# Norm matmuls of two neighbouring banks as two 64-row matmuls, one in each half of the array

### What is the reference?

```
h = max(layernorm(x), 0)
z = leaky_relu(D (A @ (D h)) @ W1 + b1, 0.1)          # D: 1 / sqrt(row sums of A)
sq = sum(z * z, axis=-1)
d2 = max(sq[:, None] + sq[None, :] - 2 * (z @ z.T), 0)
S = exp(-sqrt(d2 + 1e-10) / 2)                        # kept for the 4 nearest of each row only
A2 = S + A
out = x + D2 (A2 @ (D2 h)) @ W2 + b2                  # D2: the same of A2
```

### What was edited?

The norm matmul of a bank, over all 128 rows of the array, becomes one over 64 rows: the first bank of a pair takes the lower half and the second bank the upper half. Each half therefore needs its own high and low parts. VectorE writes the low part in partitions 32 to 63 and 96 to 127, in two operations of 32 partitions in place of one of 64, and `pick` has ones in rows 0, 32, 64 and 96.

```diff
+HALF_ARRAY = P // 2
+LOW_ROW = P // 4
...
                 pe.wait_ge(pair_free, (i * K + k) * PAIRS + (q + 1))
-                parts = ((pick[:, :], z_norm), (z_hi_now[:, k, :], z_hi), (z_hi_now[:, k, :], z_lo), (z_lo_now[:, k, :], z_hi))
+                for b in range(2):
+                    half_rows = slice(b * HALF_ARRAY, (b + 1) * HALF_ARRAY)
+                    nc.tensor.matmul(psum[:, BANK_PAIRS + 2 * (q % 2) + b, :], pick[half_rows, :], cols(z_norm, 2 * q + b)[half_rows],
+                                     start=True, stop=False)
+                parts = ((z_hi_now[:, k, :], z_hi), (z_hi_now[:, k, :], z_lo), (z_lo_now[:, k, :], z_hi))
                 for m, (lhs, rhs) in enumerate(parts):
                     for b in range(2):
                         last = nc.tensor.matmul(psum[:, BANK_PAIRS + 2 * (q % 2) + b, :], lhs, cols(rhs, 2 * q + b),
-                                                start=(m == 0), stop=(m == len(parts) - 1))
+                                                start=False, stop=(m == len(parts) - 1))
...
                     dve.wait_ge(q_split, c + 1)
-                    low = cols(z_norm, c)[P // 2:P]
-                    nc.vector.scalar_tensor_tensor(out=low, in0=ps_q[P // 2:P], scalar=-0.5, in1=low.bitcast(F32),
-                                                   op0=ALU.mult, op1=ALU.subtract).then_inc(q_done, 1)
+                    for at in (LOW_ROW, HALF_ARRAY + LOW_ROW):
+                        low = cols(z_norm, c)[at:at + LOW_ROW]
+                        last = nc.vector.scalar_tensor_tensor(out=low, in0=ps_q[at:at + LOW_ROW], scalar=-0.5, in1=low.bitcast(F32),
+                                                              op0=ALU.mult, op1=ALU.subtract)
+                    last.then_inc(q_done, 1)
...
-            nc.gpsimd.memset(pick[0:1, :].bitcast(F32), 1.0)
-            pool.drain()
-            nc.gpsimd.memset(pick[P // 2:P // 2 + 1, :].bitcast(F32), 1.0)
-            pool.drain()
+            for at in range(0, P, LOW_ROW):
+                nc.gpsimd.memset(pick[at:at + 1, :].bitcast(F32), 1.0)
+                pool.drain()
```

### What does the profiler show before the change?

How to read it: one execution, slowest core, us unless ns; L and a number is a source line. 1 busy time by engine, 2 the same in 40 slices (tenths; PEclk the granted TensorE clock), 3 DMA queues, 4 the chain that set the end, 5 groups by cost and what they waited for, 6 DMA issues and landing times.

```text
span 1045.5 us, 11309 instructions
## 1 busy us (share of the span) xinstructions
PE 913.2 (87%) x3315; PEld 611.6 (58%) x3315; DVE 810.2 (77%) x737; ACT 556.8 (53%) x609; POOL 302.7 (29%) x283
## 2 busy tenths in 40 slices
PE   6999999998899999998899999999987766865562
PEld 3444444445677777776666767767653544654452
DVE  7999999999788888848999889898892354654452
ACT  2100000004577777769888788787851454563551
POOL 2100000000120000000231321322314788887883
PEclk9999999999999999999999999999999896888886
DMA  9777777778788888850013534444348875776541
GB/s 333 274 293 282 278 284 277 287 282 330 284 337 333 333 333 335 321 182 0 1 30 71 100 77 83 91 80 90 78 100 206 310 273 185 262 260 228 170 174 46
DMA packets 51353, 216.80 MB, mean 207 GB/s; under 512 B 5888, under 2 KB 14976, under 8 KB 29824
## 3 DMA queue, kind: packets, MB, share of 16 engines
q1 hardware_dynamic: 41216, 203.44, 57.6%
q0 software_dynamic: 4736, 10.49, 3.1%
q10 hardware_dynamic: 5376, 2.56, 0.9%
HBM read 212.27 MB, written 4.19 MB: 207 GB/s over the span
## 4 chain that ended last, share of the span: by engine, by line
PE 35%; issue 28%; POOL 18%; DVE 10%; DVEq 4%; ACT 3%; DMA 1%; POOLq 1%; ACTq 0%; SPq 0%
PE psum L463 17%; POOL gathered L1095 17%; PE psum L361 6%; PE psum L487 6%; PE psum L365 4%; DVE a_lo L862 3%; DVE idx L923 2%; DVEq L922 2%; DVE top L921 2%; ACT a_hi L571 1%; DVEq L926 1%; DMA x_sb<-in_x 1%; PE psum L400 1%; ACT rows L618 1%; DMA scaled_features<-feat_now 0%
## 5 line engine op out<-in xcount | busy, mean ns | idle before, releaser
L862 DVE TENSOR_TENSOR a_lo<-ring,a_hi 128x2048 fp32r<-128x2048 f32 x104 | 237.3, 2290 | 144.0 <-ACT a_hi L571 144.0
L571 ACT ACTIVATE a_hi<-ring 128x2048 fp32r<-128x2048 f32 x104 | 198.7, 1918 | 106.5 <-PE psum L365 75.7
L343 PE MATMUL psum<-ring,feat_a 128*128 128x512 f32 x512 | 224.7, 597 | 0.0
L1095 POOL DMA_INDIRECT gathered<-scaled_features,idx_now x128 | 183.6, 1435 | 44.2 <-issue 37.6
L618 ACT ACTIVATE rows<-psum,sq_col 128x1024 f32<-128x1024 f32 x128 | 138.7, 1109 | 50.6 <-PE psum L463 45.9
L343 PEld LDWEIGHTS psum<-ring,feat_a 128*128 128x128 f32 x512 | 97.1, 192 | 116.9 <-issue 116.9
L921 DVE MAX8 top<-rows 128x8 f32<-128x4096 f32 x32 | 141.6, 4425 | 24.5 <-ACT rows L650 23.8
L923 DVE FIND_INDEX8 idx<-top,rows 128x8 uint32<-128x4096 f32 x32 | 141.4, 4419 | 0.3 <-issue 0.3
L361 PE MATMUL psum<-a_hi,feat_c_hi 128*128 128x512 f32 x160 | 75.4, 471 | 69.3 <-ACT a_hi L571 69.3
L766 DVE TENSOR_TENSOR acc<-acc,ring 128x2048 f32<-128x2048 f32 x56 | 128.7, 2298 | 5.7 <-issue 1.1
L650 ACT ACTIVATE rows<-rows 128x2048 f32<-128x2048 f32 x64 | 122.7, 1918 | 6.2 <-DVE z_norm L887 0.9
(11 more groups left out here) (105 smaller groups left out, 1036.6 us busy)
## 6 DMA issues: line engine op xcount, KB each, us to landing
ring<-in_at SPq DMA_DIRECT2D x168, 1024.0 KB, 4.9
ring<-in_at SPq DMA_DIRECT2D x28, 768.0 KB, 6.6
last_tiles<-in_at SPq DMA_DIRECT2D x4, 768.0 KB, 11.5
x_sb<-in_x SPq DMA_DIRECT2D x8, 256.0 KB, 8.8
scaled_features<-feat_now POOLq DMA_DIRECT2D x8, 256.0 KB, 3.7
gathered<-scaled_features,idx_now POOLq DMA_INDIRECT x128, 4.0
out<-out_sb ACTq DMA_DIRECT2D x8, 256.0 KB, 2.8
b_row<-in_b ACTq DMA_DIRECT2D x3, 64.0 KB, 7.5
```

Source lines behind the costliest of these rows:

```text
L343: last = nc.tensor.matmul(psum[:, bank, :], feat_a[:, t, :], ring[:, g % SLOTS, k, :], start=(t == 0), stop=(t == TILES - 1))
L571: nc.scalar.activation(a_parts[0][:, g % 2], ring[:, g % SLOTS], ACT.Copy).then_inc(hi_ready, 1)
L862: nc.vector.tensor_tensor(a_parts[1][:, g % 2], ring[:, g % SLOTS], a_parts[0][:, g % 2].bitcast(F32), ALU.subtract).then_inc(dve_groups, 1)
L1095: nc.gpsimd.indirect_dma_start(out=gathered[slot][:, m, :], out_offset=None, in_=u_d, in_offset=bass.IndirectOffsetOnAxis(ap=idx_now[:, sl ...
```

### How fast was the old version?

| | |
|---|---|
| Time, median of 3 runs | 1046.22 us (1045.4 to 1050.75) |
| Span of the profiled execution | 1045.5 us |
| TensorE matmul busy | 913.2 us (87%), 3315 matmuls |
| VectorE busy | 810.2 us (77%) |
| ScalarE busy | 556.8 us (53%) |
| Norm matmuls (line 463) | 256, from 458.6 to 770.9 us |
| Norm operation of VectorE (line 887) | one per chunk, 8 in all |
| Granted TensorE clock, 455 to 770 us | 1.00 |

### What was expected?

TensorE was taken to set the pace, with VectorE the next bound at 9.28 us a row. Terms -16.2 + 0.7 + 1.1 = -14.4 us, plus a microsecond for incomplete overlap, gave 1033 us, range 1028 to 1058.

### Did it help?

New time over old: 1.0169, so slower.

| | before | after |
|---|---|---|
| Time, median of 4 runs each | 1046.05 us | 1064.32 us (1062.27 to 1067.67) |
| Ratio to before | | 1.0169, 95% interval 1.0139 to 1.0198 |
| Span of the profiled execution | 1045.5 us | 1063.4 us |
| First search of VectorE starts | 473.06 us | 475.56 us |
| Ninth search starts | 546.83 us | 549.32 us |

The change costs 18.3 us, 1.7%: little, but well outside the interval. The starts of the searches divide the 17.9 us between the two profiled executions: 2.5 us in front of the first search, nothing over the eight rows that VectorE paces, 14.2 us over the 23 intervals in which TensorE has six early matmuls as well, and 1.2 us behind. There a row, the distance from one search to the next, went from 10.04 us to 10.66 us.

The account below looks back on a forecast made before the run.

Parts of the forecast that it names:

- TensorE sets the pace of the rows with early matmuls: Distance stage: waits run through matmuls alone, 7.46 us for 32 matmuls and 2.58 us for six early ones, 10.04 us a row.
- The two half-array matmuls overlap and save a slot of 0.233 us per pair: Distance stage: the two norm matmuls of a pair overlap in the array's two halves, saving 0.233 us four times a row.
- So a row needs 0.93 us less of TensorE, 9.11 us: Distance stage: with four overlapping pairs, TensorE's row loses 0.93 us of its 10.04 us and needs 9.11 us.
- VectorE becomes the next bound at 9.28 us a row, and caps the gain at 16.2 us: Last 23 row intervals: VectorE's 9.28 us limits the gain to 0.76 us a row, 229.6 us becoming 213.4.
- VectorE's doubled operation costs 0.7 us before the first full row and 1.1 us in sweep 2: One added VectorE operation per chunk, about 0.69 us: the last costs 0.7 us, seven others show about 0.2 us each.
- The way to slower: Switching between 128 and 64 rows empties the array, up to 0.16 us each, 0.35 us a row, about 1056 us; slower 0.35.

### Why was the prediction wrong?

The prediction was 1033 us, with a range of 1028 to 1058, and the kernel took 1064.3. A slot is the 0.233 us by which one matmul of these rows follows the other as long as both use the same number of array rows. The main cause: each time TensorE goes from matmuls over all 128 rows of the array to matmuls over 64, or back, it loses 0.196 us. The change brought eight such changes of form into each of the 32 rows of the distance stage, two for each of the four pairs of PSUM banks. They cost about 1.6 us a row, and the overlap of the two 64-row matmuls of a pair gives back 4 x 0.22 = 0.9 us. By that a row would grow by 0.7 us; measured, a row that TensorE paces grew from 10.04 to 10.66 us, and 23 of them by 14.2 us.

- **TensorE sets the pace of the rows with early matmuls.** Right. Everything that changed its time changed the kernel's: rows of 9.88, 10.66, 11.54 and 13.11 us went with kernels of 1045.6, 1064.3, 1089.5 and 1141.1 us.
- **The two half-array matmuls overlap and save a slot of 0.233 us per pair.** Right. With both put in the same half of the array the two took 0.66 us in place of 0.43, and the kernel 1089.5 us.
- **So a row needs 0.93 us less of TensorE, 9.11 us.** Wrong, and this is the step that failed. It took the overlap alone and left the changes of form out of the likeliest case, at no cost. Setting the two norm matmuls apart doubled the changes from eight to sixteen per row; against the kernel with both in one half the row rose from 11.54 to 13.11 us, 0.196 us for each. Letting the norm matmuls of neighbouring pairs adjoin halved them to four; the row was 9.88 us, and the kernel took 1045.6 us, 0.3% less than before.
- **VectorE becomes the next bound at 9.28 us a row, and caps the gain at 16.2 us.** Right, but never reached by the change. With one 128-row norm matmul left out of each pair in the kernel before, which leaves TensorE the time that was forecast, the row was 9.24 us, 17.0 us less over the 23 rows, and the kernel 16.5 us faster.
- **VectorE's doubled operation costs 0.7 us before the first full row and 1.1 us in sweep 2.** About right: from the first of these operations to the end of the last the profile shows 1.5 us more, 0.7 us of it over six chunks of sweep 2 and 0.7 us in the last operation itself. With the doubled operation alone the ratio was 1.0014 (0.9992 to 1.0035), 1.5 us, an interval that holds no difference.
- **The way to slower: the array empties at each change, up to 0.16 us each, 1056 us.** That a change of form costs TensorE time is what the runs showed, and it was held for the less likely case; that the array empties at it was not shown. Its price was the 0.160 us by which a matmul outlasts its slot; measured were 0.196 us. For two changes per pair that is 0.39 us in place of 0.32, a loss of 0.16 us per pair where 0.087 was reckoned, so 14 us over the rows and not 8. The remaining difference to 1064 is in the 2.5 us in front of the first search and 1.2 us behind the last, for which 1.8 us had been reckoned.

What the 0.196 us consist of, the rows tell in part. In the changed kernel the two products in front of a change of form take 0.57 us and the two behind it 0.57 us, each 0.10 us over two slots. The 0.10 us behind it go with a weight load that is not hidden. Inside one form a weight load of 0.19 us lies under the matmul before it. At a change it starts together with its own matmul, which then takes 0.49 us and not 0.39. The same happens in the kernel before without any change of form, where TensorE has waited: load and matmul start together, and two matmuls take 0.56 us (467.65 to 468.21 us).

```profile
467.65 0.72 PE L463 MATMUL psum<-z_norm,pick 128*128 128x512 f32 x2 [1.19 <-DVE z_norm L887]
468.21 0.63 PE L463 MATMUL psum<-z_hi,z_hi_now 128*128 128x512 f32 x2
467.65 0.30 PEld L463 LDWEIGHTS psum<-z_norm,pick 128*128 128x128 f32 x2 [1.62 <-DVE z_norm L887]
```

So about half of the price goes with a load that is not hidden. The other half passes before the load and the matmul of the new form start. Whether the array runs empty in that time no run told apart.

The Trainium skill, "TensorEngine Tiling (Array Packing)", section Key Properties, has "Changing tiling mode (not just tile) drains the TensorE". The runs agree that a change of mode costs time, and put 0.196 us on it; that this time is a drain they do not show. The Trainium skill, "TensorE: Matmul & The Clock Gate", Part 3, has matmuls in distinct row groups run concurrently. The trace agrees: two in two halves take 0.43 us with one change of form before them, two in one half 0.66 us.

The 2.5 us in front of the first search have two parts. The last norm operation of VectorE ends 1.7 us later than before. From there to the first search it is 6.27 us in place of 5.47. In this stretch TensorE's granted clock, the share of full speed that it is given, fell: over 469 to 474 us it was 0.66 on average and 0.50, the level of 1.2 GHz, from 471 to 473 us, and six products that otherwise take 1.60 us in this kernel took 2.45. In the kernel before it was 1.00 over the same stretch.

```profile
469.00:474.00 5.00, 4.53 (x21) 3.32 (x19) 0.94 (x1) 4.76 (x5) 0.53 (x2) 1.00 0.00 0
469.00:474.00 5.00, 4.65 (x13) 2.88 (x14) 0.29 (x1) 3.51 (x3) 0.53 (x2) 0.66 0.05 18
```

(Busy times by stretch, kernel before and changed kernel: behind the stretch and its length stand the busy us and instructions of PE, PEld, DVE, ACT and POOL, then the granted clock.)

| Kernel, one profile each | TensorE's wait for the norms | Lowest granted clock behind it | Norm operation to first search |
|---|---|---|---|
| Before | 1.19 us | 1.00 | 5.47 us |
| One 128-row norm matmul per pair | 1.40 us | 1.00 | 5.24 us |
| Both norm matmuls in one half | 1.57 us | 1.00 | 5.66 us |
| Changed | 1.57 us | 0.50 | 6.27 us |
| Norm matmuls set apart | 1.57 us | 0.50 | 6.56 us |
| Half the changes of form | 1.77 us | 0.50 | 6.65 us |
| Doubled VectorE operation alone | 1.89 us | 0.50 | 6.18 us |

So the clock fell in four of the five kernels with the doubled norm operation, and there the first search came 0.5 to 1.4 us later behind that operation than in the three others. What decides whether it falls stays open: two kernels with the same wait of 1.57 us differ, and no experiment was made on it.

### What carries over to other kernels?

For the matmuls of this kernel, 512 columns wide, putting a couple of 64-row matmuls side by side into the array pays one slot of 0.233 us, and going into and out of the 64-row form costs 0.196 us each way. A single couple among 128-row matmuls therefore loses 0.16 us; two couples in a row gain about 0.08 us (a row with two such blocks went from 10.04 to 9.88 us). That each further couple in the same block gains another slot is an estimate from these numbers; no run has more than two. Count the changes of form per unit of work first, and put the 64-row matmuls together, even across loop steps. The kernel with one norm matmul left out of each pair shows what an overlap at no cost was worth here: 16.5 us, as VectorE sets the pace from there on.

### What did the runs show of the hardware that was not expected?

- A change between 128-row and 64-row matmuls costs 0.196 us in either direction; matmuls of alternating form start every 0.42 us in place of every 0.233. At a granted clock of 0.50 they start every 0.72 us (480.19, 480.91 in the kernel with the norm matmuls set apart) and two of one form take 0.86 us (481.50 to 482.36), so that a change costs 0.29 us there.
- A matmul whose weight load starts together with it, behind a wait or a change of form, takes 0.50 us in place of 0.39 and delays the next by 0.10 us.
- Two weight loads into different halves take 0.19 us together, as long as one alone; two into the same half take 0.29 us.
- A VectorE operation over 32 partitions takes as long as one over 64 (medians of 0.690 and 0.695 us for 512 columns), so to split it doubles its time.
- The granted clock fell to 0.50 of full speed in four of seven profiles, for about 3 us in three of them and about 10 us in the kernel with the norm matmuls set apart, each time shortly after TensorE had waited 1.57 to 1.89 us for the norms. With the same wait of 1.57 us it stayed at 1.00 in a fifth, and with 1.19 and 1.40 us in the other two.
